# New step orders for all four compute engines of a conv-attention-MoE kernel, and filler matmuls issued one at a time

### Which function is being tuned?

```
f, g, h = x@Wf+bf, x@Wg+bg, x@Wh+bh            # 16 columns each
t  = gamma * (softmax(f @ g.T) @ h) @ Wv + bv + x          # conv stage
y  = layernorm(t)
p  = per head of 16: cumprod(cos(y + theta)), first entry replaced by a product of the others
a  = softmax(p @ p.T / 4) @ p                   # 8 heads, 256 x 256 scores each
x1 = layernorm(y + a @ Wc.T + bc)
q  = cos(x1[:, :8]) * cos(phi)
t2 = t + layernorm(x1 + relu(q @ W1.T + b1) @ W2.T + b2)
u  = layernorm(t2)
w  = top-2 of sigmoid(u @ expert_sel.T) among 32 experts, the others 0
out = t2 + sum_e w_e * relu(u @ keys_e) @ values_e          # 32 experts of 32 columns
```

### What was edited?

All four tables of places are new. The steps are the same, with the same code, and so is the work of each engine apart from the filler. They were computed anew on the assumption that an instruction of VectorE and one of GpSimd do not use SBUF at the same time. The filler steps are one matmul instead of two, and there are 71 + 33 = 104 of them instead of 41, so 104 filler matmuls instead of 82, beside the six at the start.

Orders that the places give, where the text below speaks of them (w: a filler matmul, number of them ahead of the step):

- TensorE, start, before: 4w conv_project[0], conv_project[1], 8w conv_stack[0], 2w conv_scores[0], 4w conv_stack[1], 2w conv_scores[1], conv_turn[0], 2w conv_output[0], 2w conv_project[2], conv_turn[1], 2w conv_output[1], 6w conv_stack[2], ... After: conv_project[0], conv_project[1], 7w conv_stack[0], 2w conv_scores[0], 4w conv_stack[1], 2w conv_scores[1], conv_turn[0], 3w conv_output[0], conv_turn[1], 1w conv_project[2], 5w conv_output[1], 6w conv_stack[2], 4w conv_project[3], ...
- VectorE, start, before: conv_project[0], conv_project[1], conv_stack[0], conv_scores[0], conv_stack[1], conv_scores[1], conv_turn[0], prep_phi, conv_turn[1], conv_output[0], ... After: conv_project[0], prep_phi, conv_project[1], conv_stack[0], conv_scores[0], conv_stack[1], conv_turn[0], conv_scores[1], conv_output[0], proj_norm[0], conv_turn[1], ...
- ScalarE: prep_phi goes from place 8 to place 0, ahead of both first HW copies; the cosine of batch 1 goes from behind attn_pair2[0] to behind attn_pair1[0]; moe_spread[6] goes ahead of moe_pair0[6].
- GpSimd: conv_project[2] goes ahead of conv_scores[1], and prep_w1 from place 13 to place 9, ahead of the roots of batch 1 and of conv_project[3]; prep_moe stays at place 4.
- TensorE, end: between moe_spread[6] and moe_select[7] the fillers were 4 ahead of moe_pair0[6] and 2 ahead of moe_select[7]; they are 7 ahead of moe_pair1[6] and 5 ahead of moe_transpose[7], which goes ahead of moe_pair2[6]. On VectorE norm_third[7] goes ahead of moe_pair1[6]. From moe_output[6] on there are 6 fillers instead of 4.
- In between, from attn_pair1[3] to moe_transpose[5], there is no filler in either table, and steps trade places by up to 6 on TensorE and up to 11 on the others.

```diff
--- before.py
+++ after.py
@@ -27,107 +27,107 @@
 
 ORDER = {
     "tensor": {
-        "conv_project": (2, 3, 20, 35, 47, 83, 110, 145),
-        "conv_stack": (8, 13, 27, 43, 59, 90, 122, 153),
-        "conv_scores": (10, 15, 29, 46, 74, 93, 129, 159),
-        "conv_turn": (16, 21, 37, 53, 78, 99, 135, 163),
-        "conv_output": (18, 23, 40, 62, 80, 102, 139, 173),
-        "attn_transpose": (32, 49, 73, 98, 117, 143, 166, 191),
...
-        "attn_back": (52, 70, 94, 125, 148, 172, 184, 213),
-        "prep_w1": (54,),
-        "attn_combine": (56, 75, 97, 130, 157, 175, 186, 217),
...
-        "moe_transpose": (87, 114, 141, 176, 197, 212, 229, 245),
-        "moe_select": (92, 116, 144, 178, 199, 214, 231, 247),
...
-        "moe_pair0": (106, 131, 158, 189, 208, 224, 242, 252),
-        "moe_pair1": (109, 138, 164, 192, 211, 227, 243, 254),
-        "moe_pair2": (111, 142, 165, 194, 215, 228, 244, 255),
...
-        "warm_early": (0, 1, 4, 5, 6, 7, 9, 11, 12, 14, 17, 19, 22, 24, 25, 26, 28, 30, 31, 33, 38, 44, 45, 57, 60, 65, 68, 71, 82, 88, 89, 96),
-        "warm_late": (225, 226, 233, 235, 240, 241, 246, 250, 253),
+        "conv_project": (0, 1, 28, 46, 68, 117, 150, 183),
+        "conv_stack": (9, 17, 41, 62, 87, 128, 161, 192),
+        "conv_scores": (12, 20, 47, 70, 103, 131, 166, 197),
+        "conv_turn": (21, 26, 54, 79, 109, 141, 170, 200),
+        "conv_output": (25, 34, 58, 91, 113, 145, 179, 209),
+        "attn_transpose": (49, 75, 105, 137, 156, 182, 205, 229),
...
+        "prep_w1": (60,),
...
+        "attn_back": (84, 102, 134, 169, 187, 213, 228, 254),
+        "attn_combine": (86, 106, 138, 174, 190, 215, 230, 258),
...
+        "moe_transpose": (123, 152, 178, 211, 234, 252, 275, 304),
+        "moe_select": (130, 155, 184, 216, 236, 255, 277, 306),
...
+        "moe_pair0": (144, 172, 198, 226, 247, 267, 290, 313),
+        "moe_pair1": (147, 175, 201, 231, 249, 273, 298, 316),
+        "moe_pair2": (151, 180, 204, 233, 256, 274, 305, 317),
...
+        "warm_early": (2, 3, 4, 5, 6, 7, 8, 10, 11, 13, 14, 15, 16, 18, 19, 22, 23, 24, 27, 29, 30, 31, 32, 33, 35, 36, 37, 38, 39, 40, 42, 43, 44, 45, 48, 50, 51, 52, 55, 56, 63, 64, 65, 66, 67, 71, 72, 73, 74, 81, 82, 83, 88, 93, 94, 96, 98, 99, 101, 110, 111, 114, 115, 118, 120, 121, 122, 126, 127, 132, 135),
+        "warm_late": (251, 253, 264, 265, 268, 269, 270, 271, 272, 278, 280, 281, 283, 284, 285, 291, 292, 293, 294, 295, 296, 297, 299, 300, 301, 302, 303, 308, 310, 311, 314, 315, 319),
     "scalar": {
-        "conv_project": (0, 1, 6, 14, 25, 44, 74, 98),
...
-        "proj_cos": (7, 16, 31, 46, 64, 89, 110, 128),
-        "prep_phi": (8,),
...
-        "attn_pair1": (12, 24, 41, 62, 79, 102, 119, 140),
-        "attn_pair2": (15, 27, 43, 66, 84, 103, 121, 146),
...
-        "prep_w1": (26,),
...
-        "moe_spread": (58, 80, 104, 131, 148, 164, 175, 181),
-        "moe_pair0": (61, 83, 106, 134, 150, 165, 174, 182),
...
+        "prep_phi": (0,),
+        "conv_project": (1, 2, 6, 12, 23, 45, 68, 100),
...
+        "proj_cos": (8, 15, 30, 47, 64, 89, 109, 129),
...
+        "attn_pair1": (14, 25, 42, 62, 79, 101, 118, 140),
+        "attn_pair2": (16, 27, 43, 66, 82, 106, 122, 146),
...
+        "prep_w1": (19,),
...
+        "moe_spread": (60, 81, 105, 130, 148, 163, 174, 181),
+        "moe_pair0": (61, 84, 108, 132, 150, 164, 175, 182),
...
     "vector": {
-        "conv_project": (0, 1, 11, 22, 32, 57, 85, 110),
...
-        "conv_scores": (3, 5, 19, 30, 48, 64, 95, 120),
-        "conv_turn": (6, 8, 26, 37, 53, 68, 107, 128),
-        "prep_phi": (7,),
-        "conv_output": (9, 14, 28, 45, 55, 71, 108, 135),
-        "proj_norm": (10, 17, 34, 46, 61, 84, 111, 136),
...
-        "proj_cos": (15, 25, 42, 60, 81, 103, 124, 146),
...
-        "attn_combine": (35, 49, 70, 94, 118, 137, 147, 171),
...
-        "norm_third": (58, 80, 102, 134, 156, 166, 181, 191),
...
-        "moe_pair1": (79, 104, 125, 154, 168, 180, 190, 198),
...
+        "conv_project": (0, 2, 11, 21, 31, 57, 82, 112),
+        "prep_phi": (1,),
...
+        "conv_scores": (4, 7, 18, 32, 47, 64, 94, 120),
+        "conv_turn": (6, 10, 26, 36, 52, 75, 103, 133),
+        "conv_output": (8, 15, 28, 43, 54, 76, 105, 135),
+        "proj_norm": (9, 20, 30, 44, 60, 85, 108, 136),
...
+        "proj_cos": (14, 25, 42, 61, 81, 104, 125, 146),
...
+        "attn_combine": (38, 48, 69, 99, 117, 139, 155, 170),
...
+        "norm_third": (56, 80, 100, 131, 154, 166, 181, 190),
...
+        "moe_pair1": (79, 102, 126, 153, 168, 180, 191, 198),
...
     "gpsimd": {
...
-        "conv_scores": (1, 6, 10, 12, 16, 34, 37, 45),
-        "conv_project": (2, 3, 7, 11, 17, 29, 41, 51),
+        "conv_scores": (1, 7, 13, 18, 23, 24, 35, 52),
+        "conv_project": (2, 3, 6, 11, 19, 29, 42, 53),
...
-        "proj_norm": (5, 9, 19, 24, 32, 43, 52, 61),
...
-        "prep_w1": (13,),
-        "proj_angle": (15, 18, 23, 25, 47, 56, 60, 66),
...
+        "proj_norm": (5, 10, 16, 25, 32, 43, 49, 60),
...
+        "prep_w1": (9,),
+        "proj_angle": (12, 14, 17, 36, 41, 50, 64, 70),
...
 
@@ -462,10 +462,10 @@
                     mm(bank[:, :], idle_sb[:, 0:P], idle_sb[:, :], start=True, stop=True)
 
             def warm_early(i):
-                keep_clock(hidden_ps[1], 2)
+                keep_clock(hidden_ps[1], 1)
 
             def warm_late(i):
-                keep_clock(sc_ps[0], 2)
+                keep_clock(sc_ps[0], 1)
 
             pe.wait_ge(s_idle_set, 1)
             keep_clock(hidden_ps[1], 6)
```

More of the change, by code:

```diff
@@ new lines @@
+        "ffn_output": (107, 142, 168, 199, 227, 244, 263, 288),
+        "moe_transpose": (123, 152, 178, 211, 234, 252, 275, 304),
+        "moe_select": (130, 155, 184, 216, 236, 255, 277, 306),
+        "moe_spread": (143, 167, 196, 225, 245, 266, 289, 312),
[4 rows of a table added]
+        "moe_output": (162, 193, 223, 241, 262, 287, 309, 320),
+        "warm_early": (2, 3, 4, 5, 6, 7, 8, 10, 11, 13, 14, 15, 16, 18, 19, 22, 23, 24, 27, 29, 30, 31, 32, 33, 35, 36, 37, 38, 39, 40, 42, 43, 44, 45, 48, 50, 51, 52, 55, 56, 63, 64, 65, 66, 67, 71, 72, 73, 74, 81, 82, 83, 88, 93, 94, 96, 98, 99, 101, 110, 111, 114, 115, 118, 120, 121, 122, 126, 127, 132, 135),
@@ L73 @@
-        "attn_back": (22, 36, 52, 78, 100, 120, 129, 156),
-        "prep_w1": (26,),
-        "ffn_norm": (28, 42, 60, 82, 107, 123, 135, 159),
-        "ffn_cos": (30, 48, 63, 87, 114, 136, 152, 163),
-        "ffn_transpose": (33, 54, 75, 96, 127, 143, 158, 170),
-        "ffn_hidden0": (35, 56, 77, 101, 130, 145, 161, 172),
-        "ffn_hidden1": (37, 59, 81, 105, 132, 147, 162, 173),
-        "moe_transpose": (47, 68, 92, 122, 141, 154, 168, 177),
-        "moe_select": (50, 71, 95, 125, 142, 155, 169, 179),
@@ L82 @@
-        "moe_spread": (58, 80, 104, 131, 148, 164, 175, 181),
[4 rows of a table removed]
+        "prep_phi": (0,),
+        "conv_project": (1, 2, 6, 12, 23, 45, 68, 100),
+        "conv_scores": (3, 5, 10, 20, 38, 55, 80, 107),
+        "conv_turn": (4, 7, 13, 24, 40, 59, 86, 112),
+        "proj_cos": (8, 15, 30, 47, 64, 89, 109, 129),
+        "proj_split": (9, 17, 34, 51, 69, 92, 113, 133),
[6 rows of a table added]
+        "attn_back": (26, 36, 53, 83, 98, 121, 134, 155),
+        "ffn_norm": (28, 41, 57, 87, 103, 124, 143, 159),
+        "ffn_cos": (31, 48, 65, 94, 110, 136, 153, 167),
@@ L87 @@
+        "ffn_transpose": (33, 52, 74, 99, 125, 144, 158, 170),
+        "ffn_hidden0": (35, 54, 76, 102, 127, 145, 161, 172),
+        "ffn_hidden1": (37, 56, 78, 104, 131, 147, 162, 173),
+        "moe_transpose": (46, 70, 90, 119, 139, 154, 168, 177),
+        "moe_select": (50, 73, 95, 123, 141, 156, 169, 179),
+        "moe_spread": (60, 81, 105, 130, 148, 163, 174, 181),
[4 rows of a table added]
     },
     "vector": {
-        "conv_project": (0, 1, 11, 22, 32, 57, 85, 110),
-        "conv_stack": (2, 4, 16, 27, 36, 62, 91, 119),
@@ L110 @@
-        "moe_topk": (69, 89, 115, 144, 160, 175, 185, 195),
[4 rows of a table removed]
-        "moe_output": (92, 116, 145, 162, 176, 186, 196, 201),
+        "conv_project": (0, 2, 11, 21, 31, 57, 82, 112),
+        "prep_phi": (1,),
+        "conv_stack": (3, 5, 16, 27, 41, 62, 89, 118),
+        "conv_scores": (4, 7, 18, 32, 47, 64, 94, 120),
+        "conv_turn": (6, 10, 26, 36, 52, 75, 103, 133),
+        "conv_output": (8, 15, 28, 43, 54, 76, 105, 135),
+        "proj_norm": (9, 20, 30, 44, 60, 85, 108, 136),
+        "proj_angle": (12, 23, 34, 51, 68, 92, 113, 138),
@@ new lines @@
+        "proj_reduce": (13, 24, 35, 58, 71, 95, 121, 140),
+        "proj_cos": (14, 25, 42, 61, 81, 104, 125, 146),
+        "proj_split": (17, 29, 46, 65, 84, 107, 128, 149),
+        "attn_transpose": (19, 33, 49, 67, 86, 109, 130, 152),
+        "prep_attn": (22,),
+        "attn_turn": (37, 45, 63, 93, 111, 132, 147, 167),
+        "attn_combine": (38, 48, 69, 99, 117, 139, 155, 170),
```

(8 more changed lines are left out.)

37 lines of the change are left out of this document (10 added, 27 removed), and 32 rows, old and new, of the table ORDER.

### What does the profiler show before the change?

One profiled execution on the slowest core, in us unless ns is written; L12 is line 12 of the kernel. 1 busy time (PEld: TensorE's weight loads), 2 busy tenths in 40 slices (PEclk: granted clock), 3 DMA queues, 4 the chain that ended last, 5 costly groups with the idle time before them and its releaser, 6 DMA issues. The chain is left out here.

```text
span 218.9 us, 4649 instructions
## 1 busy us (share of the span) xinstructions
PE 195.6 (89%) x1606; PEld 142.6 (65%) x1616; DVE 138.8 (63%) x451; ACT 128.9 (59%) x255; POOL 104.8 (48%) x272
## 2 busy tenths in 40 slices
PE   7995979988978988999899999898898998888994
PEld 3653545654735776777787975686576877656683
DVE  1067872576968686887777678786545675454532
ACT  2140779796868873797579586864637643512221
POOL 4596667846567555636471555545413161041100
PEclk9997899999999999999999999999799999999998
DMA  6960000000000000000000000000000000000000
GB/s 171 364 215 0 1 4 0 3 1 3 0 0 3 0 1 3 1 27 0 1 3 25 3 0 3 24 0 3 1 24 3 1 24 1 3 24 0 25 3 24
DMA packets 6280, 5.46 MB, mean 25 GB/s; under 512 B 480, under 2 KB 5744, under 8 KB 6256
## 3 DMA queue, kind: packets, MB, share of 16 engines
q1 hardware_dynamic: 5952, 5.00, 7.2%
q10 hardware_dynamic: 304, 0.16, 0.2%
HBM read 4.10 MB, written 1.05 MB: 24 GB/s over the span
## 5 line engine op out<-in xcount | busy, mean ns | idle before, releaser
L748 ACT ACTIVATE EB_<-sc_ps 128x1024 f32<-128x1024 f32 x32 | 32.7, 1023 | 7.6 <-PE sc_ps L558 7.3
L657 PE MATMUL moe_ps<-val_sb,HWT 128*128 128x128 f32 x256 | 35.0, 281 | 0.7 <-DVE HWT L1057 0.7
L672 PE MATMUL hidden_ps<-XTT,keys_sb 128*128 128x256 f32 x128 | 34.0, 388 | 0.0
L657 PEld LDWEIGHTS moe_ps<-val_sb,HWT 128*128 128x128 f32 x256 | 31.9, 196 | 1.8 <-DVE HWT L1057 1.3
L1057 DVE TENSOR_TENSOR HWT<-hidden_ps,HR 128x512 f32<-128x512 f32 x32 | 21.9, 683 | 15.9 <-ACT HR L783 8.7
L783 ACT ACTIVATE HR<-hidden_ps 128x512 f32<-128x512 f32 x32 | 19.1, 596 | 18.2 <-PE hidden_ps L672 17.9
L672 PEld LDWEIGHTS hidden_ps<-XTT,keys_sb 128*128 128x128 f32 x128 | 22.0, 190 | 4.0 <-issue 1.5
L462 PE MATMUL hidden_ps<-idle_sb 128*128 128x512 bf16 x63 | 20.4, 432 | 1.7 <-DVE idle_sb L826 1.2
L558 PE MATMUL sc_ps<-HLT 32*128 32x256 f16 x256 | 19.5, 270 | 2.4 <-ACT EB_ L748 1.7
L1114 POOL TENSOR_SCALAR var<-mv 128x2 f32<-128x2 f32 x24 | 4.6, 193 | 30.8 <-DVE mv L835 30.4
L1116 POOL TENSOR_TENSOR rstd<-var,minushalf 128x2 f32<-128x2 f32 x24 | 16.8, 701 | 2.0
(11 more groups left out here) (179 smaller groups left out, 410.7 us busy)
## 6 DMA issues: line engine op xcount, KB each, us to landing
XT<-in_xT SPq DMA_DIRECT2D x8, 128.0 KB, 5.2
out<-OB SPq DMA_DIRECT2D x8, 128.0 KB, 1.8
X<-in_x SPq DMA_DIRECT2D x7, 128.0 KB, 5.4
keys_sb<-in_keys SPq DMA_DIRECT2D x1, 512.0 KB, 5.4
val_sb<-in_values SPq DMA_DIRECT2D x1, 512.0 KB, 7.2
pb_sb<-in_pb SPq DMA_DIRECT2D x1, 464.0 KB, 5.5
w2T_sb<-in_w2T SPq DMA_DIRECT2D x1, 256.0 KB, 5.3
pa_sb<-in_pa SPq DMA_DIRECT2D x1, 190.5 KB, 2.7
```

The source lines that it names most:

```text
L657: last = mm(moe_ps[:, t * C:(t + 1) * C], HWT[:, k % 4, t * P:(t + 1) * P], val_sb[:, k, :], start=(k == 0 and t == 0), stop=(k == EB - 1) ...
L672: last = mm(hidden_ps[0][:, i * N:(i + 1) * N], keys_sb[:, k * EPB:(k + 1) * EPB, :].rearrange("p e h -> p (e h)"), XTT[:, b % 2, :], star ...
L748: fn(EB_[:, 2 * p:2 * p + 2, :, :].rearrange("p h t n -> p (h t n)"), both_ps[:, :], ACT.Exp, scale=1.0 / math.sqrt(DK)).then_inc(s_prob, 1)
```

### What were the times without the change?

| | us |
|---|---|
| median of 3 runs (lowest, highest) | 219.24 (219.11, 220.44) |
| the profiled execution, device time | 220.72 |
| its span, first to last instruction | 218.9 |
| mean granted TensorE clock in the span | 0.981 |

### What did the forecast say?

No engine is full; engines waiting for each other in fixed order bound the kernel. Head 3.1, tail 0.4 and middle 0.4 sum to 3.9 us gained: 216.8 us for the profiled execution, 215.3 median, range 212 to 218.8.

### Did it help?

The edit saved 3.7% of the run time.

The changed kernel takes 211.26 us in the median of 4 runs (210.83 to 212.32), the kernel before 219.18 us beside it: a ratio of 0.963, 95% interval 0.958 to 0.969. The profiled execution took 211.57 us with a span of 209.8, against 220.72 and 218.9.

A forecast was written before the change was run, and what follows sets the result against it.

The forecast's parts named there:

- conv_project[0]: Start, PE: without its four fillers it begins at about 5.05 instead of 6.67 us, 1.6 us earlier.
- conv_stack[0]: Start, PE: behind two conv_projects and seven fillers it gains only 0.7 to 1.0 us on its 10.82.
- prep_phi: Start, VectorE: moved beside POOL's splitting, its eight instructions take 1.4 us, up to 2.5 if they meet POOL's.
- the root: Start, POOL: batch 0's root begins at 17.1 to 17.7 instead of 20.38 us, gaining 2.7 to 3.3.
- prep_w1: POOL, moved ahead of batch 1's root: ACT's cast comes at 34.0 us, leaving 3 us of gain at attn_pair3[0].
- The head: Start, up to the first scores of attention: 3.1 us gained, from 2.3 to 3.8.
- The tail: moe_spread[6] to moe_select[7]: 8.6 instead of 9.1 us, fillers eating most of the gain; 0.4 us, from 0 to 0.9.
- The middle: Between head and tail: 0.4 us gained, bounds 1.7 lost to 3.1 gained; moved steps cost nothing themselves.
- The half clock: Middle, stretch at 156.16 us at 1.2 GHz: cost 1.7 us; it could go, or one more could come.
- Rival D: Slower: PE's gaps between attn_pair1[3] and moe_transpose[5], without fillers, drop the clock repeatedly, 1.7 us each; 222.1 us, chance 9%.
- B: The middle gains as well, line 854 freed of POOL's additions and the clock never falling: 212.6 us, chance 18%.
- C: The head's gain is given back in the middle, only 0.4 us of the tail is left: 218.8 us, chance 23%.

The follow-up runs named there:

- e6: New step orders to about 165 us, then the old orders with old fillers: 211.78 us, 0.963 of the kernel before.
- e8: Changed kernel with most of GpSimd's four additions per batch cut to 16 of 128 columns: 209.54 us, 0.953 of the kernel before.
- e11: Kernel before with only prep_phi moved earlier on VectorE and ScalarE: 217.56 us, ratio 0.990.
- e10: Kernel before without the four fillers ahead of conv_project[0]: 218.01 us, ratio 0.992.
- e9: Changed kernel without the 52 fillers behind PE's 36th step (from about 38 us on): 214.52 us, 0.975 of the kernel before.
- e7: Kernel before with most of GpSimd's four additions per batch cut to 16 of 128 columns: 215.59 us, ratio 0.982.
- e2: New order to about 50 us, then the old order: 216.32 us, 0.983 of the kernel before.
- e14: e1 with most of GpSimd's additions cut as well: 216.93 us, 0.989 of the kernel before.
- e1: New order to about 25 us, then the old order with its fillers: 217.87 us, 0.989 of the kernel before.
- e12: Kernel before with four GpSimd steps moved a little ahead in its queue: 219.08 us, ratio 0.998.
- e15: Kernel before with one step moved on each of two queues, VectorE and GpSimd: 219.37 us, ratio 1.001.
- e4: New order to about 130 us, then the old order with its tail: 215.07 us, 0.977 of the kernel before.
- e5: Old order to about 130 us, then the new order with new fillers: 220.46 us, 1.006 of the kernel before.

### Why was the prediction right in part and wrong in its size?

- *conv_project[0], conv_stack[0], prep_phi, T0[0], the root, prep_w1*: right, each. 5.17 for 5.05, 9.88 for 9.8 to 10.2, 15.54 for 15.5 to 15.8, 17.16 for 17.1 to 17.7, 33.96 for 34.0. With conv_stack[0] there was luck: in e6 and e8, whose fillers rise at 10.6 us, it begins at 10.42. prep_phi takes 0.16 to 0.29 us an instruction beside the splitting, the lower end of its bounds, and line 871 0.17 instead of 1.25. The head brought 3.0 us; forecast 3.1. e11 shows the larger part of it. That a second instruction of prep_phi, line 875, lost 1.0 us to the affine_selects as well was not read, and the 0.9 us of e10 come from it.
- *The tail*: right in size, 0.6 for 0.4, shown by e6. Its reason, that the fillers eat the rest, falls with e9: without them moe_spread[6] to moe_select[7] takes 8.50 us as well.
- *The middle* is the step that failed, "I take 0.4 us gained, little, since in-order queues drift from any plan". It is 3.9 us in executions without the stretch, above the upper bound of that term, 3.1, of which 1.7 were the clock. By the marks 1.5 of it is contention of GpSimd's additions with VectorE (e7, e8), 0.7 is order between 25 and 45 us (e2), 1.7 order from 45 us on (e14); e7 against e8 gives 2.4 for the two together. The contention term had been sized from line 854 alone, 1.4 us in all, and lines 1003 to 1011 and the splitting were not looked at. The order was given no term ("The steps moved here cost nothing themselves"): PE's waits over the whole middle, 10.8 us, do not enter the sum, only one of them is read the earlier trace rows.
- *The half clock*: the 1.7 us of the stretch measured 1.5. But the sum was carried to a median execution that has no such stretch, so for the time forecast it was neither to be won nor to be lost. What the clock could cost was real: without the new fillers the new order falls to half clock twice (e9). Rival D named the mechanism, but for the part from attn_pair1[3] to moe_transpose[5], where no filler lies; there neither the changed kernel nor e9 falls, and both falls of e9 lie where the new order has fillers. That the added fillers are what makes the new order's gain safe was no step of the prediction.
- *The rivals*: B was the right direction and 1.3 us short. C falls with e1, where the old middle keeps a lead of the head to 0.1 us; its "three engines at 70 to 90%" reads PE low, as 129.7 of 140 us are 93%.

What stays open: how far "order" and "contention" can be told apart in the middle. e12 and e15 show that an edit to the one makes the other elsewhere, and the seams of e4 and e5 cost as much as the pieces they were to measure; the split 1.5, 0.7, 1.7 holds to about 1 us, the sum 3.9 better. The 2.4 us of order also hold what other GpSimd instructions than these additions cost VectorE, which no run takes out.
